# The sort's one-hot tables with the token tile innermost, all low tables on VectorE

### Which function is being tuned?

```python
x = x + wkv(w, u, layernorm(x), ctx_2048)            # x, ctx: 64 x 64 x 256
h = layernorm(x)
logits = einsum('th,eh->te', h, router_w)            # 8 experts
top_vals, top_idx = top_k(logits, 2)
expert, weight = top_idx[:, 0], softmax(top_vals)[:, 0]
act = silu(gate(h)) * up(h)                          # 176 wide, weights of the expert
x = x + weight * down(act)                           # weights of the expert
```

### Which lines change?

The three tables get the token tile as their innermost dimension, so that neighbours in memory are 32 token tiles of one row. The index table `iota_b` is written out for all 32 token tiles, in two halves, by GpSimd in steps 0 and 2 of stage 1. VectorE makes all 32 low tables in four parts of eight; the parts of GpSimd and ScalarE are dropped. The matmuls read weights and moving columns at a distance of 32 bf16 elements, and take the parts in order.

```diff
         hot = sb("hot", [P, E, NT], BF16)
         order_b = sb("order_b", [P, P], BF16)
         one_b = sb("one_b", [P, P], BF16)
-        iota_b = sb("iota_b", [P, P], BF16)
+        iota_b = sb("iota_b", [P, P, NT], BF16)
         tile_b = sb("tile_b", [P, NT], BF16)
         same_e = sb("same_e", [P, E, NT])
         ones8 = sb("ones8", [P, E])
...
         part_hi = sb("part_hi", [P, NT])
         lo_b = sb("lo_b", [P, NT], BF16)
         hi_b = sb("hi_b", [P, NT], BF16)
-        at_lo = sb("at_lo", [P, NT, P], BF16)
-        at_hi = sb("at_hi", [P, NT, TILES], BF16)
-        num_hi = sb("num_hi", [P, NT, 2, TILES], BF16)
+        at_lo = sb("at_lo", [P, P, NT], BF16)
+        at_hi = sb("at_hi", [P, TILES, NT], BF16)
+        num_hi = sb("num_hi", [P, 2, TILES, NT], BF16)
         id_hi = sb("id_hi", [P, TILES])
         id_f = sb("id_f", [P, TILES])
         put_id = sb("put_id", [P, TILES], I32)
...
 
         route_v, hot_ready, rank_ready, lo_ready, at_hi_ready, num_hi_ready = (sem(n) for n in (
             "route_v", "hot_ready", "rank_ready", "lo_ready", "at_hi_ready", "num_hi_ready"))
-        off_lo_ready, off_sq_ready, at_lo_dve, at_lo_act, id_ready, table_ready, word_ready = (sem(n) for n in (
-            "off_lo_ready", "off_sq_ready", "at_lo_dve", "at_lo_act", "id_ready", "table_ready", "word_ready"))
+        iota_ready, at_lo_ready, id_ready, table_ready, word_ready = (sem(n) for n in (
+            "iota_ready", "at_lo_ready", "id_ready", "table_ready", "word_ready"))
 
         xg_in = sems("xg_in", 8)
         ng_ready, ngt_tr, ngt_ready, gu_ready, sg_ready, hh_ready = (sems(n, 4) for n in (
...
                 step((s // 4, s % 4), s, s // 8, s // 4 % 2)
 
 
-        LO_DVE, LO_ACT = ((0, 7), (7, 14), (14, 21)), ((21, 27), (27, 32))
-
-        def lo_args(a, b):
-            part = [P, b - a, P]
-            return (at_lo[:, a:b, :], iota_b[:, :].unsqueeze(1).to_broadcast(part),
-                    lo_b[:, a:b].unsqueeze(2).to_broadcast(part))
+        LO_PARTS = ((0, 8), (8, 16), (16, 24), (24, 32))
 
 
         LAG = 4
...
                 nc.gpsimd.tensor_scalar(xn[h][:, j, :], xr[h][:, j, :], rstd1[h][:, j:j + 1], nmr1[h][:, j:j + 1],
                                         ALU.mult, ALU.add).then_inc(xn_ready[h], 1)
 
+            def fill_iota(a, b):
+                pool.wait_ge(const_in, 16)
+                nc.gpsimd.tensor_copy(iota_b[:, a:b, :], kc[:, K_IOTA + a:K_IOTA + b].unsqueeze(2).to_broadcast([P, b - a, NT]))\
+                    .then_inc(iota_ready, 1)
+
             def step(t, s):
                 if active(s, 2):
                     denominator(back(t, 2, 2))
...
                     weigh(back(t, 1, 2))
                 if active(s, 0):
                     normalise_last(t)
+                if s in (0, 2):
+                    fill_iota(s // 2 * (P // 2), (s // 2 + 1) * (P // 2))
                 if active(s, 2):
                     residual(back(t, 2, 2))
 
...
             nc.gpsimd.memset(ones8[:, :], 1.0)
             nc.gpsimd.memset(expert_f[:, :], 0.0).then_inc(fills_ready, 1)
             run_blocks(step, 0, STEPS)
-
-
-            pool.wait_ge(lo_ready, 1)
-            for a, b in LO_ACT:
-                nc.gpsimd.tensor_tensor(*lo_args(a, b), ALU.subtract).then_inc(off_lo_ready, 1)
 
 
             for h in range(2):
...
 
 
             act.wait_ge(at_hi_ready, 1)
-            nc.scalar.activation(num_hi[:, :, 1, :], at_hi[:, :, :], ACT.Copy, scale=kc[:, K_P:K_P + 1])\
+            nc.scalar.activation(num_hi[:, 1, :, :], at_hi[:, :, :], ACT.Copy, scale=kc[:, K_P:K_P + 1])\
                 .then_inc(num_hi_ready, 1)
-
-            for c, (a, b) in enumerate(LO_ACT):
-                act.wait_ge(off_lo_ready, c + 1)
-                nc.scalar.activation(at_lo[:, a:b, :], at_lo[:, a:b, :], ACT.Square).then_inc(off_sq_ready, 1)
-                act.wait_ge(off_sq_ready, c + 1)
-                nc.scalar.activation(at_lo[:, a:b, :], at_lo[:, a:b, :], ACT.Relu, bias=kc[:, K_ONE:K_ONE + 1], scale=-1.0)\
-                    .then_inc(at_lo_act, 1)
 
 
             def evacuate3(t):
...
             nc.tensor.matmul(tot_ps, one_b[:, :], hot[:, :, :].rearrange("p e i -> p (e i)"),
                              start=True, stop=True).then_inc(rank_ready, 1)
             pe.wait_ge(num_hi_ready, 2)
-            chunks = [(LO_DVE[0], at_lo_dve, 1), (LO_ACT[0], at_lo_act, 1), (LO_DVE[1], at_lo_dve, 2),
-                      (LO_DVE[2], at_lo_dve, 3), (LO_ACT[1], at_lo_act, 2)]
-            for c, ((a, b), ready, count) in enumerate(chunks):
-                pe.wait_ge(ready, count)
+            for c, (a, b) in enumerate(LO_PARTS):
+                pe.wait_ge(at_lo_ready, c + 1)
                 for n in range(a, b):
-                    last = nc.tensor.matmul(id_ps, at_lo[:, n, :], num_hi[:, n, :, :].rearrange("p a t -> p (a t)"),
-                                            start=(c == 0 and n == a), stop=(c == len(chunks) - 1 and n == b - 1))
+                    last = nc.tensor.matmul(id_ps, at_lo[:, :, n], num_hi[:, :, :, n].rearrange("p a t -> p (a t)"),
+                                            start=(n == 0), stop=(n == NT - 1))
             last.then_inc(id_ready, 1)
 
 
...
             def setup_tables():
                 dve.wait_ge(const_in, 16)
                 vec.tensor_copy(order_b[:, :], kc[:, K_ORDER:K_ORDER + P])
-                vec.tensor_copy(iota_b[:, :], kc[:, K_IOTA:K_IOTA + P])
                 vec.tensor_copy(tile_b[:, :], kc[:, K_TILE:K_TILE + NT])
 
             def setup_router():
...
                                      op0=ALU.mult, op1=ALU.add).then_inc(lo_ready, 1)
             stats2_half(final, 1)
             stats2_join(final)
-            per_tile = [P, NT, TILES]
-            vec.tensor_tensor(at_hi[:, :, :], iota_b[:, 0:TILES].unsqueeze(1).to_broadcast(per_tile),
-                              hi_b[:, :].unsqueeze(2).to_broadcast(per_tile), ALU.is_equal).then_inc(at_hi_ready, 1)
+            per_tile = [P, TILES, NT]
+            dve.wait_ge(iota_ready, 2)
+            vec.tensor_tensor(at_hi[:, :, :], iota_b[:, 0:TILES, :], hi_b[:, :].unsqueeze(1).to_broadcast(per_tile),
+                              ALU.is_equal).then_inc(at_hi_ready, 1)
             dve.wait_ge(at_hi_ready, 1)
-            vec.tensor_tensor(num_hi[:, :, 0, :], at_hi[:, :, :],
-                              tile_b[:, :].unsqueeze(2).to_broadcast(per_tile), ALU.mult).then_inc(num_hi_ready, 1)
+            vec.tensor_tensor(num_hi[:, 0, :, :], at_hi[:, :, :], tile_b[:, :].unsqueeze(1).to_broadcast(per_tile),
+                              ALU.mult).then_inc(num_hi_ready, 1)
             dve.wait_ge(lo_ready, 1)
-            for a, b in LO_DVE:
-                vec.tensor_tensor(*lo_args(a, b), ALU.is_equal).then_inc(at_lo_dve, 1)
+            for a, b in LO_PARTS:
+                vec.tensor_tensor(at_lo[:, :, a:b], iota_b[:, :, a:b],
+                                  lo_b[:, a:b].unsqueeze(1).to_broadcast([P, P, b - a]),
+                                  ALU.is_equal).then_inc(at_lo_ready, 1)
 
             dve.wait_ge(id_ready, 1)
             link(vec.tensor_scalar(id_hi[:, :], id_ps[:, 0:TILES], float(P), float(PAD_ID), ALU.mult, ALU.add))
```

### What did one profiled run look like?

One profiled execution on the slowest core, in us unless ns is written; L12 is line 12 of the kernel. 1 busy time (PEld: TensorE's weight loads), 2 busy tenths in 40 slices (PEclk: granted clock), 3 DMA queues, 4 the chain that ended last, 5 costly groups with the idle time before them and its releaser, 6 DMA issues.

```text
span 218.2 us, 3718 instructions
## 1 busy us (share of the span) xinstructions
PE 172.2 (79%) x824; PEld 122.2 (56%) x825; DVE 162.9 (75%) x511; ACT 103.3 (47%) x271; POOL 144.9 (66%) x144
## 2 busy tenths in 40 slices
PE   0339599695995989730419999999999999999991
PEld 0223366555564665610306777777777777777771
DVE  2887999999999896989743765766666676566751
ACT  3478688894989575316402323323233233332310
POOL 1195899688696984007067777777777777777435
PEclk9999889995899788855556999999999999999998
DMA  6579578597967735232023333333233333343010
GB/s 176 198 263 365 142 252 253 158 301 263 330 194 265 232 124 138 100 103 100 3 65 110 100 109 111 99 85 101 89 104 98 89 95 107 99 101 104 29 62 0
DMA packets 20728, 31.19 MB, mean 143 GB/s; under 512 B 2559, under 2 KB 14343, under 8 KB 20713
## 3 DMA queue, kind: packets, MB, share of 16 engines
q1 hardware_dynamic: 16520, 21.27, 30.2%
q0 software_dynamic: 3744, 9.51, 14.9%
q10 hardware_dynamic: 448, 0.23, 0.4%
HBM read 22.45 MB, written 9.47 MB: 146 GB/s over the span
## 4 chain that ended last, share of the span: by engine, by line
PE 58%; DVE 27%; issue 5%; ACT 4%; DMA 3%; POOL 1%; SPq 1%; DVEq 0%; POOLq 0%; ACTq 0%
PE bank L771 22%; PE bank L791 14%; DVE sv L885 6%; PE bank L747 4%; DVE sk L885 4%; PE bank L782 4%; PE bank L685 3%; DVE six L865 3%; PE bank L686 3%; DVE six L923 3%; PE bank L675 2%; PE bank L660 2%; DVE yt L895 2%; PE bank L697 2%; DMA shared<-x 2%
## 5 line engine op out<-in xcount | busy, mean ns | idle before, releaser
L771 PE MATMUL bank<-wgu,ngt 128*128 x156 | 53.9, 469 | 0.1
L448 POOL DMA_INDIRECT out<-ob,put_id x39 | 39.7, 1017 | 17.3 <-issue 9.6
L442 POOL DMA_INDIRECT shared<-x_rows,get_id x39 | 38.1, 977 | 18.7 <-issue 8.8
L791 PE MATMUL bank<-wdn,hht 88*128 x156 | 40.1, 380 | 0.0
L1063 DVE TENSOR_TENSOR hh<-bank,sg 128x176 f32<-128x176 f32 x39 | 13.3, 342 | 32.9 <-ACT sg L626 32.9
L619 ACT ACTIVATE ngt<-bank 128x256 f32<-128x256 f32 x39 | 14.9, 383 | 40.3 <-PE bank L747 40.2
L771 PEld LDWEIGHTS bank<-wgu,ngt 128*128 128x128 f32 x156 | 27.1, 193 | 9.0 <-issue 1.0
L697 PE MATMUL bank<-kc,shared 128*128 128x128 f32 x64 | 12.2, 352 | 21.3 <-ACT shared L549 21.3
L626 ACT ACTIVATE sg<-bank 128x176 f32<-128x176 f32 x39 | 12.4, 317 | 33.7 <-PE bank L771 33.7
L791 PEld LDWEIGHTS bank<-wdn,hht 88*128 88x128 f32 x156 | 26.5, 190 | 2.4 <-issue 0.2
L697 PEld LDWEIGHTS bank<-kc,shared 128*128 128x128 f32 x64 | 9.8, 182 | 23.1 <-ACT shared L549 14.6
(11 more groups left out here) (102 smaller groups left out, 290.0 us busy)
## 6 DMA issues: line engine op xcount, KB each, us to landing
x_rows<-row SPq DMA_DIRECT2D x8, 532.0 KB, 4.1
shared<-ctx_t SPq DMA_DIRECT2D x8, 512.0 KB, 5.5
shared<-x_t SPq DMA_DIRECT2D x8, 512.0 KB, 4.7
shared<-x SPq DMA_DIRECT2D x7, 512.0 KB, 3.6
wgu<-gate_up_t SPq DMA_DIRECT2D x8, 352.0 KB, 6.1
wdn<-down_t SPq DMA_DIRECT2D x8, 176.0 KB
shared<-x_rows,get_id POOLq DMA_INDIRECT x39, 2.8
out<-ob,put_id POOLq DMA_INDIRECT x39, 2.5
```

Of the source, the lines that this page charges most:

```text
L442: pool.indirect_dma_start(out=xg[:, n, :], out_offset=None, in_=scratch, in_offset=bass.IndirectOffsetOnAxis(ap=get_id[:, n:n + 1], axis=0 ...
L448: pool.indirect_dma_start(out=out, out_offset=bass.IndirectOffsetOnAxis(ap=put_id[:, n:n + 1], axis=0), in_=ob[n % 4][:, :], in_offset=Non ...
L771: last = nc.tensor.matmul(gu_ps[k % 2][:, 0:2 * I], ngt[k][:, g, :], wgu_flat[:, g, bass.ds(at, 2 * I)], start=(g == 0), stop=(g == G - 1))
L791: last = nc.tensor.matmul(o_ps[k % 2][:, 0:C], hht[k][:, a, :], wdn_flat[:, a, bass.ds(at, C)], start=(a == 0), stop=(a == 1))
```

### How long did it take before?

| what | value |
|---|---|
| time, median of 3 runs (lowest, highest) | 221.28 us (219.72, 221.73) |
| the profiled execution's own time | 220.24 us |
| its span | 218.2 us |
| PE busy | 172.2 us (79%) |
| VectorE (DVE) busy | 162.9 us (75%) |
| GpSimd (POOL) busy | 144.9 us (66%) |
| ScalarE (ACT) busy | 103.3 us (47%) |

### What was predicted before the run?

The sort was taken to set the end while it runs, since no gather can start before its last matmul. Matmuls -1.1 us plus fills 0.3 us gave -0.8 us, so 220.5 us, range 218.4 to 222.8.

### Faster or slower?

New time over old: 1.0052, so slower.

The kernel took 222.1 us, the median of 20 runs (220.28 to 224.62); the kernel before took 220.53 us in as many (219.11 to 221.73). The ratio is 1.0052 with a 95% interval of 1.0027 to 1.0078: a small loss, 0.0052 x 220.53 = 1.15 us, where a gain of 0.8 us was forecast. The profiled execution took 221.96 us, its span is 219.8 us (before 218.2).

A forecast was written before the change was run, and what follows sets the result against it.

The forecast's parts named there:

- VectorE's tables would take half as long: Sort: packed bf16 halves 1.1 ns per element; high tables 0.7 us each, low 4 x 0.6, ready at 103.6, not 107.0 us.
- The matmuls have to wait for ScalarE's half of num_hi: Sort: this half waits for the table load ending at 101.73 us and ends at 103.09; the 32 matmuls start from there.
- The matmuls at 120 ns, a gain of 1.1 us: Sort: 64-byte read steps, unpriced; 80 ns each gains 2.3 us, 160 ns nothing; at 120 ns they end at 106.9 us.
- The fills, 0.3 us: Stage 1: two GpSimd fills of 2,048 elements, 2.5 us each, meet idle 2.97 and 2.27 us; charged 0.3 us.
- The other side, matmuls of 320 ns and 226.5 us in all: Sort: strided reads at four times the step end the matmuls at 113.3, 5 us late; slower by over 1%: 0.17.

The follow-up runs named there:

- both fills late: The changed kernel with both GpSimd fills moved behind its stage 1 work, where GpSimd is idle until the gathers: 222.26 us, ratio 1.0083 (1.0052 to 1.0113).

### Why was the prediction wrong?

**The main cause of the measured outcome.** The change lost 1.15 us because GpSimd's fill of the index table holds up VectorE early in stage 1, where VectorE has little slack: two VectorE instructions (the scaled unit matrices `diag`) took 1.34 us beside the fill instead of 0.46. The fills added alone to the kernel before, into a table that nothing reads, cost as much as the whole change: ratio 1.0046 (1.0016 to 1.0076) beside 1.0052 (1.0027 to 1.0078). The changed kernel with the table written by ScalarE in an idle stretch took the time of the kernel before: 0.9989 (0.9959 to 1.0019). From the first layer-norm term of stage 1 to the running sum of its fifth block the four kept traces with the early fill took 44.56 to 44.59 us, the four without it (the kernel before among them) 43.39 to 43.67. The gain that should have paid for it didn't come, because the 32 small matmuls went from 80 to 152 ns each; with their moving columns stored 4 bytes apart instead of 64 they took 72 ns and the kernel fell to a ratio of 0.9896 (0.9864 to 0.9927).

**VectorE's tables would take half as long: right for the low tables; the high ones gained more, by what looks like another cause.** Forecast were 0.7 us for each high table and 0.6 us for each part of the low ones; measured were 0.78, 0.81 and 2.49 us for the four parts. The parts with their tile index innermost ran at 2.49 us / 4,096 = 0.61 ns per element, those of before at 3.08 us / 2,688 = 1.15 ns. The Trainium skill, "VectorE: DVE Perf Modes", section "The perf-mode tier table", has tensor_tensor on packed bf16 in SBUF at twice the rate of the basic mode; the trace agrees. That alone doesn't take at_hi from 1.80 us and num_hi from 2.40 to 0.8. In the kernel before GpSimd made two parts of the low tables beside them, from 98.79 to 102.68 us (lines view: busy us, mean ns of one; the first row is the earlier part):

```profile
L432 POOL TENSOR_TENSOR at_lo<-iota_b,lo_b 128x768 bf16<-128x768 bf16 x1 | 1.5, 1467 | 12.6 <-DVE lo_b L1014 12.6
L432 POOL TENSOR_TENSOR at_lo<-iota_b,lo_b 128x640 bf16<-128x640 bf16 x1 | 2.5, 2467 | 0.0
```

The first part ended at 98.79 + 1.47 = 100.26 us and at_hi, begun at 99.78, 1.32 us behind that; the second ended at 102.68 and num_hi, begun at 101.61, 1.33 us behind that. The second part took longer than the first though it is smaller, and at_hi lay in it. So these rows read as turns: each instruction waited for the one of the other engine, and of the high tables' 4.20 us some 0.48 + 1.07 = 1.55 were waiting. The change took GpSimd's work away from here, and set the fill down beside VectorE elsewhere. No run took this apart.

**The matmuls have to wait for ScalarE's half of num_hi: right.** It was forecast to end 3.31 us after the start of at_hi (103.09 - 99.78) and ended 3.30 us after it (103.81 - 100.51); the matmuls began then, not when the low tables were ready.

**The matmuls at 120 ns, a gain of 1.1 us: mis-sized, and the larger part of the miss.** This term had no row and was put in the middle between 80 ns and the break-even of 160. It was 152 ns, and the sort took 8.23 us instead of 8.24: no gain. The granted clock was 0.50 both times, so the clock is not the reason. The distance of the reads is, and of one read rather than both: with the weights 4 bytes apart it was still 139 ns, with the moving columns 4 bytes apart 72 ns. The forecast had treated the two alike. The Trainium skill, "Advanced Engine Details and Errata", section "SBUF Cachelines", states that SBUF has lines of 16 bytes and that reads which take each element from another line are penalised; the moving columns agree (152 ns at 64 bytes, 72 ns at 4), while weights moved from 64 bytes to 4 made 13 ns of difference beside moving columns 64 bytes apart, and at 64 bytes cost nothing beside moving columns 4 bytes apart (72 ns).

**The fills, 0.3 us, since they meet idle time of GpSimd off the chain of waits: this is the step whose mechanism failed, and the one that turned no gain into a loss.** Their length was even overestimated (2.5 us forecast, 1.89 measured), and on GpSimd they did only use idle time. The cost came by another way: the prediction looked at what GpSimd had to spare, and not at what VectorE was doing at that moment. VectorE lost 0.90 us between the first layer-norm term and the running sum of the fifth block (44.57 us instead of 43.67). It was the first fill alone: beside the second, VectorE's scan took 2.33 us in both kernels. With 0 of 1.1 us gained and about 1.0 instead of 0.3 us paid (the fills alone in the kernel before: 0.0046 x 221), the forecast gain of 0.8 turns into a loss of 1.0, close to the measured 1.15. The measured 222.1 us lies inside the forecast range all the same, as that reached beyond the kernel before on both sides.

**The other side, matmuls of 320 ns and 226.5 us in all, didn't occur.** The way in which the time really came out slower, a fill that holds up VectorE, was not among those named.

**What stays open.** In the single traces of the two kernels only 0.87 us of the loss lie ahead of the sort (93.64 instead of 92.77 us from the first layer-norm term to the start of at_hi); 0.88 lie behind it, where the rest took 219.8 - 108.74 = 111.06 us instead of 218.2 - 108.02 = 110.18. There TensorE's clock rose from 0.50 to full speed later (windows view as above, the kernel before, then the changed one):

```profile
118.00:120.00 2.00, 2.00 (x12) 1.42 (x10) 1.12 (x5) 1.20 (x6) 1.45 (x2) 1.00 0.42 126
```

```profile
118.00:120.00 2.00, 2.00 (x6) 1.27 (x5) 0.88 (x4) 0.79 (x3) 1.42 (x2) 0.50 0.32 83
```

This isn't needed for the loss: with the fills alone added to the kernel before, the rest took 110.28 us, and the loss was there. Nor is it enough for one: the changed kernel with the ScalarE fill took 218.6 - 107.87 = 110.73 us there and lost no time in the timed runs, though its trace also has 0.51 us less ahead of the sort (92.26 us). All six traces with the new layout have a longer rest (110.71 to 111.41 us) than the two with the old (110.18 and 110.28), and why the clock rises later there was not settled.

### What carries over to other kernels?

Before work is given to an idle GpSimd, read what VectorE does in the same microseconds: GpSimd's idle time was free, but one fill of two made VectorE pay 0.9 us, the other nothing, and ScalarE could write the same table without a measurable loss. A layout that makes one engine fast has to be priced at every reader: here the moving columns of a matmul wanted neighbours in memory, and pairs of two tiles were enough to keep both the matmul (72 ns) and most of VectorE's gain. A gain that arrives at an engine which then runs slower by the same amount is invisible in the total; take it apart by timeline, from the first instruction of the stretch to the last.

### What did the runs show of the hardware?

- A GpSimd cast of 2,048 elements from SBUF to SBUF (1.89 us) stopped VectorE instructions of several kinds for most of their overlap: an f32 tensor_scalar from SBUF to SBUF (1.34 instead of 0.46 us for two), a tensor_tensor with two SBUF inputs (2.36 instead of 0.69 us). Instructions that read or write PSUM beside such a fill kept their time: the copy of exp_w into a bank that began 0.08 us before the fill its 0.67 us, the scan from a bank its 2.33 us. The Trainium skill, "SBUF — State Buffer", section "SBUF: two separate sides", describes a port pair that VectorE in such forms and GpSimd take as an exclusive lock for the whole instruction; the traces agree.
- GpSimd took longer as well, as if it had waited for VectorE in its turn: two fills back to back beside VectorE's tensor_tensor took 4.19 us instead of 2 x 1.89 = 3.78, and in the kernel before the GpSimd instruction that VectorE's at_hi overlapped took 2.47 us for 640 elements where 768 had taken 1.47.
- ScalarE wrote the same 4,096 elements in 3.69 us, 0.90 ns each, beside VectorE and without slowing it.
- With a moving operand of 78 bf16 columns a matmul came every 72 to 80 ns at the lower clock where the columns lay 2 or 4 bytes apart, and every 152 ns at 64 bytes; weights of 128 columns 64 bytes apart didn't slow it (72 ns).
- In pairs of two elements VectorE kept its doubled rate for num_hi (0.81 us), but not for at_hi (1.17 us instead of 0.78) and at_lo (3.77 instead of 2.49 us); the first operand of the latter two is the index table, read two elements in every 32.
- The later TensorE's clock rose from 0.50 to 1.00 in stage 3, the longer the rest of the kernel took: 110.18 us where it rose about 9.9 us behind the last small matmul (kernel before), 110.28 with 10.1 (fills alone), 111.06 with 11.8 (the change), 111.41 with 12.4 (both fills late). By these four traces a delay of 1 us costs about half a us, an estimate.
